# Second expert stage on sorted tokens: padded tiles of one expert instead of every expert for every token

**Profile.** The page is one execution under the profiler, slowest core; times in us unless marked ns, Lnnn a source line. Parts: engine busy times, 40 slices in busy tenths (PEclk is TensorE's granted clock), DMA queues, the critical chain, the costliest instruction groups (busy, mean ns, idle before and its releaser), DMA issues.

```text
span 779.0 us, 11809 instructions
## 1 busy us (share of the span) xinstructions
PE 770.6 (99%) x3645; PEld 464.0 (60%) x3645; DVE 675.6 (87%) x1350; ACT 615.9 (79%) x1018; POOL 200.4 (26%) x261
## 2 busy tenths in 40 slices
PE   8999999999999999999999999999999999999998
PEld 5778888888773333333333333333498788888887
DVE  7997878789769999999999999999547887878786
ACT  4886777676778999999999999999715767777763
POOL 3117522333301111111111112111112046333331
PEclk9999999999999999999999999999999999999999
DMA  7021212110473111111311111120000034102111
GB/s 207 28 112 54 109 54 108 55 54 1 162 284 114 42 49 54 55 55 55 110 55 54 55 55 55 54 82 1 2 1 1 28 112 150 66 22 86 55 54 55
DMA packets 25429, 54.65 MB, mean 70 GB/s; under 512 B 5280, under 2 KB 10784, under 8 KB 23328
## 3 DMA queue, kind: packets, MB, share of 16 engines
q1 hardware_dynamic: 25376, 54.00, 20.4%
HBM read 44.42 MB, written 9.57 MB: 69 GB/s over the span
## 4 chain that ended last, share of the span: by engine, by line
PE 91%; DVE 4%; ACT 2%; issue 1%; SPq 1%; DMA 1%; POOL 0%; DVEq 0%
PE ps L1008 30%; PE ps L996 11%; PE ps L440 7%; PE ps L441 7%; PE ps L429 7%; PE ps L442 7%; PE ps L431 7%; PE ps L430 7%; PE ps L1015 4%; DVE hlo L718 1%; ACT ef L1087 1%; PE ps L409 1%; DVE hhi L714 1%; PE ps L983 1%; PE ps L981 1%
## 5 line engine op out<-in xcount | busy, mean ns | idle before, releaser
L1151 DVE TENSOR_SCALAR_CACHE_REDUCE ef<-ps 128x1024 f32<-128x1024 f32 x256 | 307.2, 1214 | 6.6 <-PE ps L996 0.2
L1087 ACT ACTIVATE ef<-ef,nmax 128x1024 f32<-128x1024 f32 x256 | 293.9, 1148 | 8.9 <-DVE ef L1151 2.3
L1008 PE MATMUL ps<-ef,vs 128*64 128x512 f32 x1024 | 247.9, 605 | 0.2
L525 ACT ACTIVATE ps<-ps,b_sb 128x512 f32<-128x512 f32 x256 | 169.3, 664 | 88.0 <-PE ps L431 86.0
L718 DVE TENSOR_TENSOR hlo<-ps,hhi 128x512 fp32r<-128x512 f32 x256 | 165.5, 685 | 4.1
L1008 PEld LDWEIGHTS ps<-ef,vs 128*64 128x64 f32 x1024 | 62.6, 136 | 120.5 <-issue 108.2
L714 DVE CAST hhi<-ps 128x512 fp32r<-128x512 f32 x128 | 87.6, 685 | 46.9 <-ACT ps L525 46.8
L1195 POOL TENSOR_TENSOR vs<-V,rsum 128x128 f32<-128x128 f32 x128 | 51.3, 401 | 294.1 <-DVE rsum L1157 294.1
L574 POOL TENSOR_TENSOR acc<-acc,ysc 128x512 f32<-128x512 f32 x55 | 70.7, 1289 | 150.7 <-DVE ysc L741 150.1
L429 PE MATMUL ps<-xhi,w1lo 128*128 128x512 f32 x256 | 101.9, 398 | 0.8 <-DVE hlo L718 0.8
L440 PE MATMUL ps<-hhi,w2lo 128*128 128x512 f32 x256 | 100.9, 394 | 0.8 <-DVE gT L792 0.8
(11 more groups left out here) (106 smaller groups left out, 672.1 us busy)
## 6 DMA issues: line engine op xcount, KB each, us to landing
gb<-gates SPq DMA_DIRECT2D x16, 1024.0 KB, 4.6
qs<-qk_parts SPq DMA_DIRECT2D x32, 256.0 KB, 3.3
ks<-qk_parts SPq DMA_DIRECT2D x32, 256.0 KB, 4.0
w1raw<-in_w SPq DMA_DIRECT2D x16, 256.0 KB, 4.6
w2raw<-in_w SPq DMA_DIRECT2D x16, 256.0 KB, 5.2
qk_parts<-sthi SPq DMA_DIRECT2D x16, 256.0 KB, 2.3
qk_parts<-stlo SPq DMA_DIRECT2D x16, 256.0 KB, 3.0
xt<-in_x SPq DMA_DIRECT2D x4, 256.0 KB, 3.8
```

What stands on the lines that cost most here:

```text
L525: nc.scalar.activation(bank(mc), bank(mc), ACT.Gelu, bias=b1_sb[:, u, mc:mc + 1]).then_inc(F.gelu, 1)
L1008: last = nc.tensor.matmul(bank(6 + half)[x * VD:(x + 1) * VD, :], vs[:, t % VRING, x * VD:(x + 1) * VD], ef[:, (2 * t + x) % ERING, half * ...
L1087: nc.scalar.activation(ef[:, c, :], ef[:, c, :], ACT.Exp, scale=-1.0, bias=nmax[:, c:c + 1], accum_out=esum[:, c:c + 1]).then_inc(s_exp, 1)
L1151: nc.vector.tensor_scalar(ef[:, c, :], bank(slot_bank(u), 2), -1.0, None, ALU.mult, ALU.min, accum_out=nmax[:, c:c + 1]).then_inc(s_max, 1)
```

**Timings so far.**

| | value |
|---|---|
| time, median of three runs | 781.24 us |
| span of the profiled execution | 779.0 us |
| PE busy, share of the span | 770.6 us, 99% |
| DVE busy | 675.6 us, 87% |
| ACT busy | 615.9 us, 79% |
| POOL busy | 200.4 us, 26% |
| granted TensorE clock, all 40 slices | 9 (90% or more) |
| chain that ended last, PE share | 91% |
| first PE row of the output projection | 560.15 us |

**Computes.**

```python
def _L0_ffn_ref(x, Wr, br, W1, b1, W2, b2):
    flat = x.reshape(-1, h)
    logits = flat @ Wr + br
    probs = jax.nn.softmax(logits, axis=-1)
    vals, idx = jax.lax.top_k(probs, K)                 # K = 2 of E = 8
    w = vals / (jnp.sum(vals, axis=-1, keepdims=True) + EPS)
    for e in range(E):
        we = jnp.sum(w * (idx == e), axis=-1)           # 0 for an expert that was not picked
        hmid = jax.nn.gelu(flat @ W1[e] + b1[e], approximate=False)
        y = hmid @ W2[e] + b2[e]
        out_acc = out_acc + we[:, None] * y
        weight_acc = weight_acc + we
    out = out_acc / (weight_acc[:, None] + EPS)
...
x = x + 0.5 * _L0_ffn_ref(_layernorm(x), Wr, br, W1, b1, W2, b2)
x = x + _L0_attn_ref(_layernorm(x), ...)                # 16 heads, keys of 16, values of 64
x = x + 0.5 * _L0_ffn_ref(_layernorm(x), Wr, br, W1, b1, W2, b2)
```

**Modification.** The first expert stage and attention stay as they are, except that small pattern tiles and bias rows are made ahead, and the second stage's weights are loaded whole during attention. The second stage is written anew. It works in two halves of 1024 tokens (one batch each). After residual and norm, the router picks two experts for each token. A prefix count by matmuls (with a matrix of ones, and one of ones below the diagonal) gives each of the 2048 token copies of a half a slot, so that each expert's copies begin at a multiple of 128. GpSimd sends the rows of a half to these slots in DRAM with 16 indirect transfers of 128 rows. The slots are read back as 23 tiles of 128 rows (the largest number that eight padded experts can need), four tiles at a time, and the expert of each tile is read from memory into a register. For each tile there are three fp32r matmuls of 512 columns for the hidden layer, a bias added by VectorE, GELU by ScalarE, four transposes, a copy, and four output matmuls of 128 columns on plain fp32 data (no split). The result goes back to DRAM, to the place of its token and pick, by one indirect transfer for each tile. At the end of a half the results are read, scaled by their gates and added to the residual.

The diff, cut to its core:

```diff
 LN_EPS = 1e-5
 EPS = 1e-9
 SCALE = float(KD) ** -0.5
+HT = NT // 2
+TILES = 2 * HT + E - 1
+QT = 4
+QUADS = -(-TILES // QT)
+ROW = D + 1
+RSB = D + 4
+XRING, YRING = 3, 4
+SUMS = 7
+BLANK = 4 * N
 
 
 C_ID, C_PRI = 0, P
...
@@ -938,7 +902,7 @@
                 sp.wait_ge(s_s, 2 * first_step(k - 1))
                 load_pair(k)
                 if k == NP:
-                    first_weights_sync(sp, ffns[1])
+                    experts_sync(sp)
 
         def att_pe(pe):
             n = norms[1]
...
+        def tile_of(J):
+
+            h, j = divmod(J, TILES)
+            q, tt = divmod(j, QT)
+            return h, h * QUADS + q, h * TILES + q * QT, tt
+
...
+        def experts_sync(sp):
+            sp.wait_ge(s_pat, 2)
+            sp.dma_start(e1raw[:, :].rearrange("p (e n) -> p e n", e=E), w1.rearrange("e p n -> p e n")).then_inc(s_e1, 16)
+            sp.dma_start(e2[:, :].rearrange("p (e n) -> p e n", e=E), w2.rearrange("e p n -> p e n")).then_inc(s_e2, 16)
+            sp.wait_ge(s_rows, 16 * (MC + 1))
+            sp.dma_start(b2row[:, :], b2d.rearrange("e d -> (e d)").unsqueeze(0).broadcast_to([P, E * D])).then_inc(s_b2, 16)
+            for S in halves:
+                sp.dma_start(S.slots.rearrange("(j p) r -> p j r", p=P),
+                             blank[:, 0:ROW].unsqueeze(1).broadcast_to([P, TILES, ROW])).then_inc(s_blank[S.h], 16)
...
+
+            def load_quad(Q):
+                h, q = divmod(Q, QUADS)
+                S = halves[h]
+                if q == 0:
+                    sp.wait_ge(S.sent, 16 * 2 * HT)
+                if Q >= XRING:
+                    wait_scattered(sp, quad_end(Q - XRING))
+                n = quad_size(Q)
+                sp.dma_start(xs_sb[:, Q % XRING, 0:n, 0:ROW],
+                             S.slots[q * QT * P:(q * QT + n) * P, :].rearrange("(j p) r -> p j r", p=P)
+                             ).then_inc(s_xs[Q % XRING], 16)
+
+            def load_picked(h):
+                S = halves[h]
+                sp.dma_start(yl[:, h, :, :, :], S.picked.rearrange("(k t p) d -> p k t d", k=2, p=P)).then_inc(S.yl, 16)
+
...
+            def rank(h):
+                S = halves[h]
+                pe.wait_ge(h_sel, h + 1)
+                nc.tensor.matmul(rank_cols(h), below[:, :], sel[:, h, :], start=True, stop=False)
+                for j in range(1, HT + 1):
+                    last = nc.tensor.matmul(rank_cols(h)[:, j * E:], ones[:, :], sel[:, h, 0:(HT + 1 - j) * E],
+                                            start=False, stop=(j == HT))
+                last.then_inc(h_rank, 1)
+
+            group(0, 0)
+            group(0, 1)
+            group(1, 0)
+            forward(0, 0)
+            forward(0, 1)
+            logits(0)
+            group(1, 1)
+            pe.wait_ge(s_pat, 2)
+            rank(0)
...
+            forward(1, 0)
+            forward(1, 1)
+            logits(1)
+            rank(1)
...
+            def hidden(J):
+                h, Q, first, tt = tile_of(J)
+                if tt == 0:
+                    if Q % QUADS == 0:
+                        pe.wait_ge(h_te, h + 1)
+                    at = Q % QUADS * QT
+                    _, expert[Q] = nc.values_load_multi_w_load_instructions(
+                        ste[0:1, h, at:at + QT], engines=[mybir.EngineType.PE], min_val=0, max_val=E - 1)
+                    pe.wait_ge(s_tlo, Q + 1)
+                if J == 0:
+                    pe.wait_ge(s_e1lo, 1)
+                    pe.wait_ge(h_res, 2)
+                if J >= 2:
+                    pe.wait_ge(s_pre, J - 1)
+                e = expert[Q][tt]
+                cols = slice(tt * P, (tt + 1) * P)
+                o = bank(J % 2)
+                nc.tensor.matmul(o, thi[:, Q % 2, cols], e1lo[:, bass.ds(e * M, M)], start=True, stop=False)
+                nc.tensor.matmul(o, tlo[:, Q % 2, cols], e1hi[:, bass.ds(e * M, M)], start=False, stop=False)
+                nc.tensor.matmul(o, thi[:, Q % 2, cols], e1hi[:, bass.ds(e * M, M)], start=False, stop=True).then_inc(s_h, 1)
...
+            def middle(J):
+                pe.wait_ge(s_gel, J + 1)
+                if J >= 2:
+                    pe.wait_ge(s_hts, J - 1)
+                elif J == 0:
+                    pe.wait_ge(h_res, 4)
+                for mc in range(MC):
+                    last = nc.tensor.transpose(bank(2 + J % 2)[:, mc * P:(mc + 1) * P],
+                                               gel[:, J % 2, mc * P:(mc + 1) * P], ident)
+                last.then_inc(s_ht, 1)
...
+                    pe.wait_ge(s_e2, 16)
+                    pe.wait_ge(h_xf, 4)
+                e = expert[Q][tt]
+                y = bank(5 + J % 2)[:, 0:D]
+                for mc in range(MC):
+                    last = nc.tensor.matmul(y, hts[:, J % 2, mc * P:(mc + 1) * P], e2[:, bass.ds(e * (MC * D) + mc * D, D)],
+                                            start=(mc == 0), stop=(mc == MC - 1))
+                last.then_inc(s_y, 1)
+
+            turn(0)
+            for J in range(ALL + 2):
+                if J < ALL:
+                    h, Q, first, tt = tile_of(J)
+                    hidden(J)
+                    if tt == 1 and Q + 1 < 2 * QUADS:
+                        turn(Q + 1)
+                if 1 <= J <= ALL:
+                    middle(J - 1)
+                if J >= 2:
+                    output(J - 2)
...
+        def sparse_act(act):
+            act.wait_ge(s_e1, 16)
+            act.wait_ge(s_vs, STEPS)
+            for part in range(4):
+                cols = slice(part * 2 * M, (part + 1) * 2 * M)
+                nc.scalar.activation(e1hi[:, cols], e1raw[:, cols], ACT.Copy).then_inc(s_e1hi, 1)
+
+            def twin(h, g):
+                S = halves[h]
+                act.wait_ge(h_xn, 2 * h + g + 1)
+                at = slice(g * TPG, (g + 1) * TPG)
+                nc.scalar.activation(xa[h][:, 1, at, 0:D], xa[h][:, 0, at, 0:D], ACT.Copy).then_inc(h_twin, 1)
...
+            def gelu(J):
+                act.wait_ge(s_pre, J + 1)
+                if J >= 2:
+                    act.wait_ge(s_ht, J - 1)
+                nc.scalar.activation(gel[:, J % 2, :], pre[:, J % 2, :], ACT.Gelu).then_inc(s_gel, 1)
+
+            def turned(J):
+                act.wait_ge(s_ht, J + 1)
+                if J >= 2:
+                    act.wait_ge(s_y, J - 1)
+                nc.scalar.activation(hts[:, J % 2, :], bank(2 + J % 2), ACT.Copy).then_inc(s_hts, 1)
...
+            def route(h):
+                S = halves[h]
...
+                link(nc.vector.tensor_tensor(pr_h, logit_cols(h).rearrange("p (t e) -> p t e", e=E),
+                                             br_sb[:, :].unsqueeze(1).broadcast_to([P, HT, E]), ALU.add))
+                linked()
+                link(nc.vector.tensor_reduce(col_h[0], pr_h, AX.X, ALU.max))
+                linked()
+                nc.vector.tensor_tensor(pr_h, pr_h, over(col_h[0]), ALU.subtract).then_inc(h_sh, 1)
+                dve.wait_ge(h_sh, h + 1)
+                link(nc.vector.scalar_tensor_tensor(gw_h, pr_h, 0.0, prio, ALU.is_equal, ALU.mult))
...
+                nc.vector.tensor_tensor(sel[:, h, 0:HT * E].rearrange("p (t e) -> p t e", e=E), pick_h[:, 0, :, :],
+                                        pick_h[:, 1, :, :], ALU.add).then_inc(h_sel, 1)
...
+                dve.wait_ge(h_rank, h + 1)
+                rk = rank_cols(h)
+                num, base = snum[:, h, :], sbase[:, h, :]
+                link(nc.vector.tensor_tensor(scmp[:, h, :, :], rk[:, HT * E:].unsqueeze(2).broadcast_to([P, E, HT]),
+                                             full[:, :].unsqueeze(1).broadcast_to([P, E, HT]), ALU.is_gt))
+                linked()
+                link(nc.vector.tensor_reduce(num[:, 1:E + 1], scmp[:, h, :, :], AX.X, ALU.add))
+                linked()
+                link(nc.vector.tensor_tensor_scan(base, ones[:, 0:E].bitcast(F32), num[:, 0:E], 0.0, ALU.mult, ALU.add))
+                linked()
+                link(nc.vector.scalar_tensor_tensor(gw_h, base.unsqueeze(1).broadcast_to([P, HT, E]), float(P),
+                                                    rk[:, 0:HT * E].rearrange("p (t e) -> p t e", e=E), ALU.mult, ALU.add))
+                linked()
+                link(nc.vector.tensor_tensor(prod_h, pick_h, twice(gw_h), ALU.mult))
+                linked()
+                with nc.allow_low_precision(reason="whole numbers below 2 ** 13"):
+                    nc.vector.tensor_reduce(spos[:, h, :, :], prod_h, AX.X, ALU.add).then_inc(h_pos, 1)
+                link(nc.vector.tensor_tensor(stcmp[:, h, :, :], base[:, 1:E].unsqueeze(1).broadcast_to([P, QT * QUADS, E - 1]),
+                                             steps[:, :].unsqueeze(2).broadcast_to([P, QT * QUADS, E - 1]), ALU.is_le))
+                linked()
+                with nc.allow_low_precision(reason="whole numbers below 2 ** 13"):
```

(292 more changed lines are left out.)

283 lines of the change are left out of this document (215 added, 68 removed).

**Estimate beforehand.** TensorE was taken to bound the second expert stage (busy 79.62 of 80 us). Projection from 560.15 us, tiles from near 631 to near 754 us and about 15 us after gave a 766 us span, 768 us time, range 738 to 812.

**Outcome.** Change in run time: +3.2%.

The changed kernel takes 805.25 us (median of four runs, 803.17 to 812.32) against 781.34 us in runs beside it. The ratio is 1.0322, with a 95% interval of 1.028 to 1.0365: 24 us slower. The profiled execution has a span of 802.8 us.

The account below looks back on a forecast made before the run.

Parts of the forecast that it names:

- what is new on the path lies ahead of the tiles and behind them: Second expert stage: added path is routing and sends before the tiles, then scatter, read-back, sums and store after them.
- the way to the other side: TensorE idles some 50 us, clock halves, or an indirect transfer costs 2 us: 795 us or more; slower 0.30.
- the price of an indirect transfer: GpSimd, sends and scatters: no row prices one, estimated 1.2 us, about what a 128x512 subtraction needs (1.29 us).
- The smaller sum on TensorE: Second stage: 768 passes, about 180 us, go; 46 tiles come at 2.15 us, 2.6 us with waits, 120 us.
- half of the work goes: Summary for the second expert stage: half the work is removed, and the serial front takes most of it back.
- The serial front: Ahead of the tiles: projection groups to about 582 us, first slots about 596 us, sends, tiles starting near 631 us.
- the last norm: On GpSimd: the second half's last norm waits behind 16 indirect transfers; its own 16 stand ahead of the first scatter.
- The clock: TensorE's granted clock, 1.00 in the kernel before, might fall to half; named among the ways to 795 us or more.
- 123 us of tiles: Tile loop: starts near 631 us, ring of four results holds until about 650 us, other 40 end near 754 us.
- 15 us of tail: After the tiles: last scatter, read-back of 1 MB, 16 sums and store add about 15 us.

**Why the direction was wrong and the new stage right.**

**Where the 24 us come from.** The main cause is outside the stage that was rewritten. The new stage is 8 us faster than the old one, and something else in the same change costs 32 us. Five small transfers that turn the bias tensors into rows, element by element, were put into the sync engine's queue ahead of the weights of the first stage's third and fourth experts. Their issue holds the queue for 36.3 us, the weights of the third expert are issued at 45.53 us and not at 11.23 us, and TensorE stands still for 27.0 us in the first expert stage. The rows read ready-made from inputs, and nothing else changed, the kernel takes 773.3 us in place of 805.25 us. The same transfers added to the old kernel take it from 780.98 to 803.74 us. The same bytes moved in runs of 512 bytes and more, from the same place in the queue, give 773.13 us. So it is the moving of single 4-byte elements, not the five transfers and not their place.

The Trainium skill, "DMA: Bandwidth & Descriptors", section "Rules for kernel authors", says that a non-contiguous last dimension lowers to one descriptor per element and should be rearranged. The traces agree. With the rows read ready-made there are 5475 packets under 512 bytes, and with the five transfers 10635. The 5160 between them are about the 5120 elements, and with contiguous rows the issue fell from 36.3 to 3.7 us.

**The step that failed.** The forecast said that what is new on the path lies ahead of the tiles and behind them. It took everything before the output projection as unchanged, ending at 560.15 us, and so put the cost of the newly added bias transfers at nothing. It looked for the way to the other side in TensorE's clock and the price of an indirect transfer. In the changed kernel the projection starts 31.4 us later. The term was not mis-sized. It was missing. The description of the change named the bias rows as made ahead, and the forecast did not ask what queue they go through, in what sizes, and who stands behind them. That the measured time lies inside the range of 738 to 812 us is luck: the range allowed for a loss in the new stage, and no term of it stood for this one. The way to the other side that the forecast named (795 us or more) has the right size, but its cause is the wrong one. TensorE did stand idle in the new stage and its granted clock did fall to 0.50, and the stage still took 210 us, less than the old one's 219 us.

**The smaller sum on TensorE: right.** The forecast had 2.15 us of TensorE work for a tile and 2.6 us with waits. In steady state the changed kernel starts a tile's first hidden pass at 719.74 us and that of the fourth tile after it at 729.40 us, which is 2.4 us a tile. The forecast's summary that half of the work goes was more than its own terms gave: 180 us out and 46 times 2.15 us in leave 81 us of 219 us. TensorE's busy time fell by 63.5 us.

**The serial front: right in its mechanism and nearly in its size.** The serial front is the chain that must end before the first tile can start: router, count, sends, read-back. The forecast said that it takes back most of what the smaller work gives, with the tiles starting 71 us after the projection does. In the changed kernel the first tile's first matmul is at 663.12 us, 71.5 us after the projection's start at 591.58 us, and without the element-wise transfers it is 73.1 us. The cause named, the last norm queued on GpSimd behind 16 sends, is shown by a run. With that norm moved ahead of the sends the kernel takes 762.26 us in place of 773.3 us. Counted from the projection's start, the first tile comes only 3.4 us earlier and the last send 10.4 us earlier. From the first tile to the last result it then takes 113.6 us in place of 119.8 us. So the larger part of the gain lies in the tiles, whose first scatters stand behind the last send, and not in their earlier start.

**The price of an indirect transfer: right.** It was estimated at 1.2 us, and it is 1.28 us from start to start (0.97 us busy and 0.30 us between). GpSimd's own rate sets the end of the sends. Once the sends are done and the loop runs steadily, the scatters of the tiles mostly start 2 to 3 us apart, and GpSimd waits for VectorE between them.

**The clock: named, and not priced by a run.** It fell to half in both idle stretches (granted 0.50, 1.2 GHz). From 650 to 660 us all work runs at half clock. The first hidden passes of the new stage at 663 us are still 0.43 us apart, and from 670 us on the granted clock is 1.00 while the tiles run, but for a dip from 680 to 700 us (0.80 and 0.69). After the hole in the first stage ten passes start 0.43 us apart and not 0.23 us, which is an estimated 2 us. No run takes the clock's cost by itself. It is part of both the stage's 210 us and the loss in the first stage.

**The whole.** For the kernel without the element-wise transfers the forecast of a span of 766 us stands beside 769.2 us measured. The forecast's own terms (tiles ended near 754 us, and 15 us behind them) add up to 769 us and not to 766 us, a slip of 3 us. From the projection's start it has 71 us to the first tile, 123 us of tiles and 15 us of tail. Measured are 73.1, 119.8 and 17.3 us. So the closeness of the total is in part errors that cancel.

**What stays open.** The removal of the transfers gives 32 us, and adding them to the old kernel costs 22.8 us. In the profiled executions the output projection starts 32.6 us later with them in the first pair of kernels (591.58 and 559.01 us) and 23.8 us later in the second (583.98 and 560.15 us). The two shifts differ by 8.7 us. Of these, 5.6 us is the longer stand of TensorE (27.0 against 21.4 us). Another 1.5 us is a wait for keys in attention that is 3.0 us with the transfers and 1.5 us without. The last 1.6 us follow that wait. After the longer one the granted clock is 0.79 from 445 to 450 us and the next matmuls take 6.6 us, and after the shorter one it stays at 1.00 and the same matmuls take 5.1 us. Why the issue of the same five transfers took 36.3 us in one kernel and 32.6 us in the other was not tried.

**What to carry to other kernels.**

A new stage that needs a re-laid-out tensor pays where the re-layout is issued, not where it is used: look at the issue time in the queue's rows and at who stands behind it, and move elements only in contiguous runs (or have them laid out ahead). When a sparse stage replaces a dense one, the matmuls saved are easy to count; what decides is the chain from router to first tile, so order each engine's queue by what the next engine waits for and put bulk sends last. Before the rewritten stage is judged, compare the time at which it starts in the two traces.

**What the runs showed of the hardware.**

- Five transfers of 1024 single 4-byte elements held the sync queue for 0.83, 4.43, 9.41, 13.47 and 7.98 us in the changed kernel, and for 1.17, 5.25, 4.76, 16.29 and 5.02 us when they were added to the old one. A contiguous load of 256 KB in the same queue takes 0.43 us to issue.
- The 256 KB load behind them took 8.45 us to issue, and the next one 23.29 us from issue to landing, against a median of 5.2 us in the kernel before. Small packets still run after the last issue has ended at 45.5 us: 350 of the 380 packets from 54 to 60 us are under 512 bytes. From 60 to 78 us they are few (63 of 345), and the loads are slow all the same. What holds them there was not traced.
- The DMA engines were 73% busy at 3 GB/s from 20 to 30 us and 96% busy at 43 GB/s from 60 to 70 us. Busy share alone does not say that bandwidth is used.
- An indirect transfer of 128 rows takes GpSimd 1.28 us from one start to the next when they are queued back to back (0.97 us busy, 0.30 us between), for sends of 516 bytes a row and for scatters of 512 bytes alike.
